# Metaformer block on one core: the scalings of the values divided eleven to five between ScalarE and GpSimd, in a new order of the mixer

## Chip, cores and metric

One core of one Trainium2 chip runs the whole program. The metric is the device time of one execution in microseconds. The engines have short names in the views: PE is TensorE (PEld its weight loads), ACT is ScalarE, DVE is VectorE, POOL is GpSimd, and SP is SyncE, which issues most transfers.

## What is computed

The input x has 32 × 16 × 16 × 192 numbers in float32: 32 batches of 16 pieces of 16 rows, 192 channels each. First a mixer is added to x, then a feed-forward part. Cut to what matters (`W_router` with `expert_bias` chooses the two experts of each row):

```python
xn  = layernorm(layernorm(x)) * gamma + beta
q, k, v = heads(relu(xn @ wq) + eps), heads(relu(xn @ wk) + eps), heads(xn @ wv)   # 12 heads of 16
kv  = einsum('bhnwd,bhnwe->bhnde', k, v)         # one 16x16 matrix per piece and head
kv  = einsum('ij,bhjde->bhide', w_piece, kv)     # every piece mixes all 16 pieces
out = einsum('bhnwd,bhnde->bhnwe', q, kv)
x   = x + out @ w_out + b_out
t   = layernorm(x)
x   = t + shared_expert(t) + top2_of_8_experts(t)   # SwiGLU experts, softmax over the two logits
```

## The kernel before

The program has two stages. **Stage A** is the mixer and the routing: 32 batches of 256 rows, two tiles (J = 2) of 128 rows each. **Stage B** is the experts: 136 tiles of routed rows and 64 of the shared expert, from about 476 us on. The change touches stage A only.

Stage A is a software pipeline of 38 steps, written out with no loop left. Every engine has a function `step_a(s)`, and the order of the calls in it is written by hand: a stage called with k works in step s on batch s + k, and a helper `reach` waits for a semaphore until the batch that it names has come. So a step holds work on seven batches, and each engine runs its own list strictly in order. What the stages do, with their lines:

- **The rows of x.** SP loads a batch of x (L454, `xin`, four buffers); the load for batch s + 2 waits for `res_ok` of batch s − 2, which is the residual of the same step, as that frees its buffer. DVE takes `statistics` (L679) and `moments` (L686), ScalarE the square root (L1010), DVE `invert` (L692, a reciprocal) and `normalise` (L700). The last 64 of the 192 channels are copied on to a second block of 128 columns by `repeat_last` on POOL (copy at L378); that completes `xn_twice`. PE turns the rows by `transpose_x` (L1085, L1086), ScalarE copies the result out of PSUM (`copy_xt`, L968) and rounds its high part (`split_x_high`, L974), DVE makes the low part (`split_x_low`, L706, tile `xl`).
- **q, k and v.** PE: `project_kv` and `project_q` (L1076). DVE maps q (`q_map`, L715) and k (`k_map`, L725), ScalarE copies v (L1005, tile `vs`).
- **The mixing of pieces.** `vs` is scaled by each of the 16 columns of `w_piece`: 16 scalings of 128 × 384 numbers per batch. POOL does the first `VX_POOL` = 6 (L588), ScalarE the other ten (L978): one, then `copy_xt` and `split_x_high`, six, then two PSUM copies, one, the root for the second norm, two. PE then runs `mix_kv` (L1119) in two halves of 96 channels, each half releasing `mix_ok[h]`; DVE masks each half to the heads (`own_heads`, L733, tile `kvbd`).
- **The output.** PE: `apply_q` (L1147) by halves; ScalarE copies (L1030, L1031); PE `transpose_o` (L1159); ScalarE and DVE split it (L998 `oh`, `split_o` L744 `ol`); PE `project_out`; DVE `residual` (L752); then the second norm: `statistics2` (L758), `moments2` (L764), ScalarE's root (L1042), `invert2` (L770), `normalise2` (L777).
- **The routing.** PE `transpose_x2` (L1167, L1168), ScalarE's copy of it (L1035, L1036, `copy_x2t` in the change), PE `route`, DVE `add_bias`, `largest`, `experts`, `one_hot` (L810, tile `hot`); POOL counts rows (`count_rows`, L385 to L394), PE `rank_rows`, DVE `add_region`, `own_ranks`, `sum_places`; POOL writes the table by four indirect transfers (`scatter`, L571 to L578).
- **The experts' weights**, a quarter of an expert per step in four kinds of part: ScalarE rounds the high half (L991), and `split_low` (L374) subtracts it, on DVE for part 2 and on POOL for parts 0, 1 and 3 (part 3 is `wd`, 128 × 576).

One bank of PSUM serves `transpose_x`, `transpose_x2` and `transpose_o` in turn: each waits until the engines have copied out what the one before left there. A scaling writes a buffer `vx` that `mix_kv` of the batch before reads, so both shares of the scalings wait for `mix_ok[1]` (POOL before its first, ScalarE before its first).

Of the kernel before, what the change touches and what calls it, by code (L numbers as in the profile page):

```python
# [21 lines left out]
P = 128  # L22
# [21 lines left out]
VX_POOL = 6  # L44
# [65 lines left out]
def metaformer(nc, x, gamma, beta, w_qkv, w_out, b_out, piece_t, wg_s, wu_s, wd_s, wg_r, wu_r, wd_r,  # L110
# [3 lines left out]
    with ExitStack() as ctx:  # L114
# [415 lines left out]
        def _(pool):  # L530
# [60 lines left out]
            def repeat_last(rows, ready, done, s, k):  # L591

                reach_alone(pool, pool_passed, (ready, s.n(k + 1)))
                copy_on(pool, rows[:, :, C:CX], rows[:, :, P:C]).then_inc(done, 1)
# [44 lines left out]
        def _(dve):  # L639
# [199 lines left out]
            def step_a(s):  # L839
                if s.number() == 0:  # L840
                    dve.wait_ge(small_in, 16 * 10)

                for k, stage in ((-3, moments2), (-3, invert2), (-3, normalise2), (-5, store_gap),
                                 (1, statistics), (-2, split_o),
                                 (1, moments), (0, q_map), (1, invert), (-4, add_bias), (-5, add_region), (1, normalise),
                                 (-4, largest), (-5, own_ranks), (-1, lambda s, k: own_heads(s, k, 0)), (-4, experts),
                                 (-5, sum_places), (0, k_map), (-1, lambda s, k: own_heads(s, k, 1)),
                                 (1, split_x_low), (-4, one_hot),
                                 (-2, residual), (-2, statistics2)):
                    if batches(s, k):  # L850
                        stage(s, k)
                    if stage is split_o:
                        for part in shared_parts(s, dve):
                            split_low(dve, dve_passed, part, 0)
                    if stage is residual and parts(s, 0) and s.slot(0, U) == 2:

                        split_low(dve, dve_passed, s, 0)
                    if stage is one_hot and batches(s, -4) and counts_late(s):
                        count_rows(dve, dve_passed, s, -4)
                        if s.number() == BATCH + 3:  # L860
                            reach_alone(dve, dve_passed, (so_far_ok, BATCH))
                            dve.tensor_copy(taken_in_all[:, :], so_far[:, BATCH % 2, :]).then_inc(total_in_ok, 1)
# [93 lines left out]
        def _(act):  # L956
# [18 lines left out]

            def scale_v(s, first, last):
# [15 lines left out]

            def step_a(s):
                if batches(s, -2):
# [4 lines left out]
                    ins.then_inc(oh_ok, 1)  # L999
                if batches(s, 0):  # L1000
# [6 lines left out]
                if batches(s, 1):  # L1007
                    reach(act, mv_ok, s.n(1 + 1))
                    reach(act, rstd_ok, s.n(1))
                    act.activation(std1[:, :], mv[:, s.slot(1, 2), :, 1], ACT.Sqrt, scale=1.0 + EPS_LN, bias=eps[:, 0:1]).then_inc(std_ok, 1)  # L1010
                if parts(s, 0):
                    split_part(s, 0)
                for part in shared_parts(s, act):
                    split_part(part, 0)
                if batches(s, 0):
# [4 lines left out]
                    scale_v(s, VX_POOL, VX_POOL + 1)  # L1020
                if batches(s, 1):
                    copy_xt(s, 1)
                    split_x_high(s, 1)
                if batches(s, 0):
                    scale_v(s, VX_POOL + 1, PIECES - 3)
                if batches(s, -1):
                    reach(act, orow_ok, s.n(-1 + 1))
                    reach(act, xt_ps_ok, at_most(s.n(1 + 1), BATCH))
                    attended = orow_ps.rearrange("p (j c) -> p j c", j=J)
                    act.activation(o_rows[:, :, 0:C], attended, ACT.Copy)  # L1030
                    act.activation(o_rows[:, :, C:CX], attended[:, :, P:C], ACT.Copy).then_inc(orow_copied, 1)  # L1031
                if batches(s, -3):
                    reach(act, x2_ps_ok, s.n(-3 + 1))
                    reach(act, xl_ok, at_most(s.n(1 + 1), BATCH))
                    act.activation(x2t[:, 0, :], xt_ps[:, 0, :], ACT.Copy)  # L1035
                    act.activation(x2t[0:CB, 1, :], xt_ps[0:CB, 1, :], ACT.Copy).then_inc(x2t_ok, 1)  # L1036
                if batches(s, 0):
                    scale_v(s, PIECES - 3, PIECES - 2)
# [4 lines left out]
                if batches(s, 0):  # L1043
                    scale_v(s, PIECES - 2, PIECES)
# [24 lines left out]
        def _(pe):  # L1069
# [38 lines left out]
            def mix_kv(s, k):  # L1108

                reach(pe, k_ok, s.n(k + 1))  # L1110
                for h in range(2):
                    reach(pe, kvbd_ok[h], s.n(k))
                reach(pe, vx_pool, s.n(k + 1))
                reach(pe, vx_act, s.n(k + 1))
                for h in range(2):
                    for j in range(J):
                        for g in range(HALF // PAIR):
                            c = slice(h * HALF + g * PAIR, h * HALF + (g + 1) * PAIR)
                            ins = pe.matmul(mix_ps[h][g * PAIR:(g + 1) * PAIR, :], ks[:, j, c], vx[:, j, :, c],  # L1119
                                            start=j == 0, stop=j == J - 1, tile_position=(0, g * PAIR))  # L1120
                    ins.then_inc(mix_ok[h], 1)
# [58 lines left out]
            def rank_rows(s, k):  # L1180
# [4 lines left out]
                reach(pe, logit_ok, at_most(s.n(k + 1), BATCH))  # L1185
# [3 lines left out]
            def step_a(s):  # L1189
                if s.number() == 0:  # L1190
                    pe.wait_ge(small_in, 16 * 10)
                for k, stage in ((0, project_kv), (-2, transpose_o), (0, project_q), (-5, rank_rows), (-4, route),
                                 (-1, mix_kv), (1, transpose_x), (-1, lambda s, k: apply_q(s, k, 0)),
# [112 lines left out]
```

## Time and profile before

| | |
|---|---|
| three runs | 1168.02, 1169.62, 1167.89 us; median 1168.02 us |
| profiled execution | 1169.01 us, of which the span in the trace is 1167.2 us |
| mean granted clock of TensorE | 0.976 |
| PE busy | 1049.5 us (90% of the span) |
| DVE busy | 833.6 us (71%) |
| POOL busy | 611.3 us (52%) |
| ACT busy | 573.8 us (49%) |

The shares are means over both stages: POOL, for one, is busy in eight tenths or more of most slices of stage A and in some five tenths of stage B. The chain that ended last runs through PE nearly all the way (PE 55%, 3% of issue, all else 1% or less), which tells little of stage A, where PE has short waits in every step. So what is read there is the spacing of like instructions in successive steps, and what ended the waits.

### The profile page before, as it was taken

How to read it: one execution, taken by the hardware profiler on the slowest of the kernel's cores; microseconds unless marked ns; L12 is line 12 of the kernel's file. 1: busy time of each engine (PE TensorE's matmuls, PEld its weight loads, DVE VectorE, ACT ScalarE, POOL GpSimd, SP SyncE). 2: the span in 40 equal slices, each digit the busy share in tenths (PEclk: the TensorE clock that was granted, in tenths of full speed). 3: DMA queues.
4: the chain of work that ended last, by engine and by line, in shares of the span. 5: the costliest groups of instructions: out<-in, count | busy, mean ns of one | idle time of the engine just before them, and what ended most of it. 6: DMA issues, size and time to landing. Idle time of an engine off the chain costs nothing.

```text
span 1167.2 us, 31379 instructions
## 1 busy us (share of the span) xinstructions
PE 1049.5 (90%) x8681; PEld 911.0 (78%) x8682; DVE 833.6 (71%) x2261; ACT 573.8 (49%) x1378; POOL 611.3 (52%) x904
## 2 busy tenths in 40 slices
PE   2999999999999985399999999999999999999997
PEld 2666665666666653399999999899999999999997
DVE  4688788888888778255555555555555568888888
ACT  2777776777767763133333333333333333433332
POOL 3358888888888876455555555555555530000000
PEclk9999999999999996699999999999999999999999
DMA  2442222222322222122222222222222225555554
GB/s 56 134 134 73 80 84 71 66 72 79 88 63 73 76 68 74 39 65 69 65 67 68 67 68 67 68 67 68 63 67 68 67 67 172 168 166 165 163 166 126
DMA packets 144165, 102.85 MB, mean 88 GB/s; under 512 B 62226, under 2 KB 137300, under 8 KB 144084
## 3 DMA queue, kind: packets, MB, share of 16 engines
q1 hardware_dynamic: 126932, 69.56, 22.0%
q0 software_dynamic: 17152, 32.27, 9.0%
q8 instruction: 43, 0.70, 0.2%
q14 instruction: 38, 0.31, 0.1%
HBM read 62.11 MB, written 39.65 MB: 87 GB/s over the span
## 4 chain that ended last, share of the span: by engine, by line
PE 55%; issue 3%; DMA 1%; DVE 0%; POOL 0%; ACT 0%; SPq 0%; POOLq 0%; DVEq 0%
PE bank L1076 31%; PE bank L1244 15%; PE bank L1255 6%; PE bank L1222 4%; DMA y_rows<-vx,tile_dest 1%; DMA vx<-xn_rows,tile_ids 0%; DMA vx<-xn_rows 0%; POOL table L578 0%; DVE ol L911 0%; ACT oh L1055 0%; DVE vx L936 0%; DVE vx L951 0%; DVE vx L924 0%; DVE vx L946 0%; DVE xl L915 0%
## 5 line engine op out<-in xcount | busy, mean ns | idle before, releaser
L1055 ACT ACTIVATE oh<-bank 128x384 fp32r<-128x384 f32 x200 | 98.2, 491 | 320.0 <-PE bank L1255 318.3
L626 POOL DMA_INDIRECT y_rows<-vx,tile_dest x136 | 133.7, 983 | 169.1 <-DMA y_rows<-vx,tile_dest 108.5
L978 ACT ACTIVATE vx<-vs,piece 128x384 f32<-128x384 f32 x320 | 175.0, 606 | 76.1 <-PE bank L1119 76.1
L931 DVE TENSOR_TENSOR vx<-vx,bank 128x384 f32<-128x384 f32 x200 | 110.8, 554 | 139.4 <-ACT vx L1064 119.2
L1244 PE MATMUL bank<-wd,oh 128*128 (+1 forms) x600 | 175.7, 347 | 2.4 <-DVE ol L911 2.3
L1076 PE MATMUL bank<-wa_h,xh 128*128 (+1 forms) x400 | 153.8, 384 | 26.0 <-issue 26.0
L578 POOL DMA_INDIRECT table<-ids,place x128 | 127.1, 993 | 56.3 <-issue 31.1
L619 POOL DMA_INDIRECT vx<-xn_rows,tile_ids x133 | 128.0, 963 | 48.2 <-issue 38.1
L1064 ACT ACTIVATE vx<-bank 128x384 f32<-128x384 f32 x200 | 98.3, 492 | 99.7 <-PE bank L1076 99.7
L911 DVE TENSOR_TENSOR ol<-bank,oh 128x384 fp32r<-128x384 f32 x200 | 111.5, 557 | 42.7 <-ACT oh L1055 40.0
L946 DVE TENSOR_REDUCE vx<-bank 128x192 f32<-128x384 f32 x200 | 111.4, 557 | 38.7 <-PE bank L1244 38.7
L588 POOL TENSOR_SCALAR vx<-vs,piece 128x384 f32<-128x384 f32 x192 | 128.4, 686 | 15.4 <-PE bank L1119 15.4
L1076 PE MATMUL bank<-wa_h,xl 128*128 (+1 forms) x400 | 136.1, 340 | 0.0
L1076 PE MATMUL bank<-wa_l,xh 128*128 (+1 forms) x400 | 135.9, 340 | 0.0
L1076 PE MATMUL bank<-wb,xl 128*128 (+1 forms) x400 | 135.8, 339 | 0.0
L1076 PE MATMUL bank<-wb,xh 128*128 (+1 forms) x400 | 135.6, 339 | 0.0
L1119 PE MATMUL bank<-vx,ks 128*32 128x512 f32 x768 | 118.0, 603 | 0.0
L733 DVE TENSOR_TENSOR kvbd<-bank,own_head 96x1536 f32<-96x1536 f32 x64 | 111.4, 1740 | 3.6 <-PE bank L1119 3.6
L1076 PEld LDWEIGHTS bank<-wa_h,xh 128*128 128x128 f32 x400 | 76.0, 190 | 33.7 <-issue 33.7
L1244 PEld LDWEIGHTS bank<-wd,oh 128*128 128x128 f32 x600 | 98.3, 191 | 3.2 <-DVE ol L911 3.2
L1222 PE MATMUL bank<-ident,vx 128*128 128x128 f32 x400 | 77.3, 275 | 24.4 <-DMA vx<-xn_rows,tile_ids 22.2
L1255 PE MATMUL bank<-ident,vx 128*128 128x128 f32 x600 | 97.9, 272 | 0.0
(192 smaller groups left out, 2275.1 us busy)
## 6 DMA issues: line engine op xcount, KB each, us to landing
vx<-y_rows SPq DMA_DIRECT2D x64, 192.0 KB, 2.5
vx<-xn_rows SPq DMA_DIRECT2D x64, 128.0 KB, 2.2
xin<-in_x_dram SPq DMA_DIRECT2D x32, 192.0 KB, 2.5
res_rows<-res SPq DMA_DIRECT2D x32, 192.0 KB, 2.7
xn_rows<-xn SPq DMA_DIRECT2D x32, 192.0 KB
xin<-res_rows SPq DMA_DIRECT2D x64, 96.0 KB, 2.1
out_dram<-vx SPq DMA_DIRECT2D x64, 96.0 KB, 1.7
table<-fill SPq DMA_DIRECT2D x5, 832.0 KB, 5.0
```

What stands on the lines that cost most here:

```text
L578: pool.indirect_dma_start(table, bass.IndirectOffsetOnAxis(ap=place[:, slot, m:m + 1], axis=0), ids[:, slot, j, c, :].bitcast(U32), None). ...
L588: ins = pool.tensor_scalar(vx[:, :, i, :], vs[:, :, :], piece[:, i:i + 1], 1.0, ALU.mult, ALU.mult)
L619: pool.indirect_dma_start(xg[:, slot, :], None, xn2_rows, bass.IndirectOffsetOnAxis(ap=tile_ids[:, slot:slot + 1], axis=0)).then_inc(xg_in ...
L626: pool.indirect_dma_start(y_rows, bass.IndirectOffsetOnAxis(ap=tile_dest[:, slot:slot + 1], axis=0), yo[:, slot, :], None).then_inc(y_put[ ...
L733: dve.tensor_tensor(kvbd[:, h, :, :].rearrange("p i (g c) -> p i g c", c=PAIR), mix_ps[h][0:HALF, :].rearrange("p (i c) -> p i c", c=PAIR) ...
L911: dve.tensor_tensor(hl[:, :], h_ps[:, 0:FC * P], hh[:, :].bitcast(F32), ALU.subtract).then_inc(b_hl, 1)
L978: ins = act.activation(vx[:, :, i, :], vs[:, :, :], ACT.Copy, scale=piece[:, i:i + 1])
L1076: ins = pe.matmul(out, left, right, start=n == 0, stop=n == len(terms) - 1)
L1119: ins = pe.matmul(mix_ps[h][g * PAIR:(g + 1) * PAIR, :], ks[:, j, c], vx[:, j, :, c], start=j == 0, stop=j == J - 1, tile_position=(0, g * ...
L1222: ins = pe.transpose(bank[0][:, h * P:(h + 1) * P], xg[:, slot, h * P:(h + 1) * P], ident[:, :])
L1244: ins = pe.matmul(y[:, 0:parts * C], left[:, f * P:(f + 1) * P], wd[:, one, f, 0:parts, :].rearrange("p o n c -> p (o n c)"), start=n == 0 ...
L1255: ins = pe.transpose(h_ps[:, r], hid[:, slot, r], ident[:, :])
```

## The change

`VX_POOL` goes from 6 to 5: POOL does five scalings of a batch and ScalarE eleven. POOL loses two more pieces of work: the copy of the last 64 channels (`repeat_last`) goes to ScalarE, where it stands ahead of `copy_xt`, and part 3 of the weight split goes to DVE, right behind `residual`. And the order of the stages in a step is written anew on PE, DVE and ScalarE:

```diff
-VX_POOL = 6
+VX_POOL = 5
...
             def step_a(s):      # POOL
-                if batches(s, 1):
-                    repeat_last(xn, xn_ok, xn_twice, s, 1)
                 if batches(s, 0):
                     scale_v(s, 0)
-                if parts(s, 0) and s.slot(0, U) != 2:
+                if parts(s, 0) and s.slot(0, U) < 2:
                     split_low(pool, pool_passed, s, 0)
...
             def step_a(s):      # DVE
+                for k, stage in ((-3, moments2), (1, statistics), (1, moments), (-3, invert2), (-3, normalise2), (-5, store_gap),
...
-                    if stage is residual and parts(s, 0) and s.slot(0, U) == 2:
+                    if stage is residual and parts(s, 0) and s.slot(0, U) >= 2:
                         split_low(dve, dve_passed, s, 0)
...
             def step_a(s):      # ScalarE, behind oh, the first norm's root, vs and split_part
+                if batches(s, 1):
+                    reach(act, xn_ok, s.n(1 + 1))
+                    act.activation(xn[:, :, C:CX], xn[:, :, P:C], ACT.Copy).then_inc(xn_twice, 1)
+                    copy_xt(s, 1)
+                    split_x_high(s, 1)
                 if batches(s, 0):
                     reach(act, v_ok, s.n(0 + 1))
                     reach(act, mix_ok[1], s.n(0))
...
-                    scale_v(s, VX_POOL, VX_POOL + 1)
+                    scale_v(s, VX_POOL, VX_POOL + 5)
+                if batches(s, -3):
+                    copy_x2t(s, -3)
+                if batches(s, -1):
+                    copy_attended(s, -1)
                 if batches(s, 0):
-                    scale_v(s, PIECES - 3, PIECES - 2)
+                    scale_v(s, VX_POOL + 5, VX_POOL + 7)
...
-                    scale_v(s, PIECES - 2, PIECES)
+                    scale_v(s, VX_POOL + 7, PIECES)
...
-            def mix_kv(s, k):
+            def mix_kv(s, k, h):
                 reach(pe, k_ok, s.n(k + 1))
-                for h in range(2):
-                    reach(pe, kvbd_ok[h], s.n(k))
+                reach(pe, kvbd_ok[h], s.n(k))
...
             def route(s, k):
                 reach(pe, x2t_ok, s.n(k + 1))
+                reach(pe, rank_ok, s.n(k - 1))
...
             def rank_rows(s, k):
-                reach(pe, logit_ok, at_most(s.n(k + 1), BATCH))
+                reach(pe, logit_ok, at_most(s.n(k + 1 + 1), BATCH))
...
             def step_a(s):      # PE
+                for k, stage in ((0, project_kv), (-2, transpose_o), (0, project_q), (-4, route),
+                                 (-1, lambda s, k: mix_kv(s, k, 0)), (1, transpose_x), (-5, rank_rows), (-1, lambda s, k: mix_kv(s, k, 1)),
...
```

The moved instructions stand in these pieces of the engines' orders (rows that bear on nothing are left out). In the first, PE's order from `rank_rows` or `route` to the first `apply_q` before the change:

```order
L1076 MATMUL bank<-taken_b,before 128x16 [waits res_ok,logit_ok,rank_ok,so_far_ok]
L1076 MATMUL bank<-router_w,xt 128x8 [waits res_ok,x2t_ok]
L1119 MATMUL bank<-vx,ks 32x512 [waits vx_pool,kvbd_ok1,vx_act,kvbd_ok0,k_ok]
L1119 MATMUL bank<-vx,ks 32x512 x11
L1085 MATMUL bank<-ident,xn 128x128 [waits x2t_ok,ol_ok,xn_twice]
L1086 MATMUL bank<-ident,xn 128x128
L1147 MATMUL bank<-kvbd,qs 32x96 [waits kvbd_ok0,orow_copied,q_ok]
```

The same piece of PE's order in the changed kernel:

```order
L1078 MATMUL bank<-router_w,xt 128x8 [waits res_ok,rank_ok,x2t_ok]
L1119 MATMUL bank<-vx,ks 32x512 [waits vx_pool,vx_act,kvbd_ok0,k_ok]
L1119 MATMUL bank<-vx,ks 32x512 x5
L1087 MATMUL bank<-ident,xn 128x128 [waits x2t_ok,ol_ok,xn_twice]
L1088 MATMUL bank<-ident,xn 128x128
L1078 MATMUL bank<-taken_b,before 128x16 [waits res_ok,logit_ok,rank_ok,so_far_ok]
L1119 MATMUL bank<-vx,ks 32x512 [waits vx_pool,vx_act,kvbd_ok1,k_ok]
L1119 MATMUL bank<-vx,ks 32x512 x5
L1147 MATMUL bank<-kvbd,qs 32x96 [waits kvbd_ok0,orow_copied,q_ok]
```

`transpose_x` (tiles ident and xn) stood behind both halves of `mix_kv` (tiles vx and ks) and now stands between them, with `rank_rows` (taken_b, so_far_b) behind it.

DVE's order from the second norm's statistics to `q_map`, before the change (bn and mv on `xin` belong to the next batch's first norm, those on `res` to the second norm):

```order
L758 BN_STATS bn<-res 128x6 [waits mv2_ok,res_ok]
L764 BN_AGGR mv<-bn 128x2 [waits bn2_ok]
L770 RECIPROCAL rstd<-std 128x2 [waits xn2_ok,std2_ok]
L777 TENSOR_SCALAR xn<-res,mv,rstd 128x192 [waits x2_ps_ok,xn2_out,rstd2_ok]
L804 TENSOR_TENSOR second<-top 128x2 [waits top_ok]
L679 BN_STATS bn<-xin 128x6 [waits mv_ok,x_in2]
L744 TENSOR_TENSOR ol<-bank,oh 128x256 [waits proj_ok,oh_ok]
L686 BN_AGGR mv<-bn 128x2 [waits xn_ok,bn_ok]
L715 TENSOR_SCALAR qs<-bank 96x2x16x8 [waits orow_ok,q_ps_ok]
```

The same in the changed kernel, down to `split_o`:

```order
L751 BN_STATS bn<-res 128x6 [waits mv2_ok,res_ok]
L757 BN_AGGR mv<-bn 128x2 [waits bn2_ok]
L672 BN_STATS bn<-xin 128x6 [waits mv_ok,x_in2]
L679 BN_AGGR mv<-bn 128x2 [waits xn_ok,bn_ok]
L763 RECIPROCAL rstd<-std 128x2 [waits xn2_ok,std2_ok]
L770 TENSOR_SCALAR xn<-res,mv,rstd 128x192 [waits x2_ps_ok,xn2_out,rstd2_ok]
L797 TENSOR_TENSOR second<-top 128x2 [waits top_ok]
L708 TENSOR_SCALAR qs<-bank 96x2x16x8 [waits orow_ok,q_ps_ok]
L685 RECIPROCAL rstd<-std 128x2 [waits xn_ok,std_ok]
L693 TENSOR_SCALAR xn<-xin,mv,rstd 128x192 [waits o_ps_ok,xt_ps_ok,rstd_ok]
L737 TENSOR_TENSOR ol<-bank,oh 128x256 [waits proj_ok,oh_ok]
```

`statistics` and `moments` of the next batch's x, which wait for its load (`x_in2`), moved ahead of `invert2` and `normalise2`, and `q_map`, `invert` and `normalise` moved ahead of `split_o` (tile ol).

DVE's order from the first `own_heads` to `residual` before the change (without the smaller routing stages):

```order
L733 TENSOR_TENSOR kvbd<-bank,own_head 96x1536 [waits orow_ok,mix_ok0]
L798 MAX_INDEX top_i<-top,logit 128x8 [waits hot_ok,top_ok]
L836 TENSOR_REDUCE place_f<-hot_rank 128x4 [waits place_ok,hot_rank_ok]
L725 TENSOR_SCALAR ks<-bank 128x192 [waits mix_ok1,v_ok]
L733 TENSOR_TENSOR kvbd<-bank,own_head 96x1536 [waits orow_ok,mix_ok1]
L706 TENSOR_TENSOR xl<-xt,xh 128x512 [waits xh_ok]
L810 TENSOR_TENSOR hot<-iota_e,top_i 128x32 [waits taken_ok,places_ok,top_i_ok]
L752 TENSOR_TENSOR res<-xin,bank 128x384 [waits xn2_ok,res_out,proj_ok]
```

The same in the changed kernel:

```order
L726 TENSOR_TENSOR kvbd<-bank,own_head 96x1536 [waits orow_ok,mix_ok0]
L813 TENSOR_TENSOR rank<-bank,region_e 128x16 [waits hot_rank_ok,logit_ps_ok,rank_ps_ok]
L791 MAX_INDEX top_i<-top,logit 128x8 [waits hot_ok,top_ok]
L821 TENSOR_TENSOR hot_rank<-hot,rank 128x16 [waits places_ok,rank_ok]
L829 TENSOR_REDUCE place_f<-hot_rank 128x4 [waits place_ok,hot_rank_ok]
L726 TENSOR_TENSOR kvbd<-bank,own_head 96x1536 [waits orow_ok,mix_ok1]
L699 TENSOR_TENSOR xl<-xt,xh 128x512 [waits xh_ok]
L718 TENSOR_SCALAR ks<-bank 128x192 [waits mix_ok1,v_ok]
L803 TENSOR_TENSOR hot<-iota_e,top_i 128x32 [waits taken_ok,places_ok,top_i_ok]
L745 TENSOR_TENSOR res<-xin,bank 128x384 [waits xn2_ok,res_out,proj_ok]
```

`k_map` (tile ks) moved from ahead of the second `own_heads` to behind `split_x_low` (tile xl), and `one_hot` (tile hot) now stands behind `k_map`.

## Rows read from the trace of the kernel before

**Rows 1.** Waits, 52 to 419 us: engine, line, releaser: us in total, times, longest.

```profile
ACT vx L978 <- PE bank L1119: 67.4, 28, 2.7
...
PE bank L1159 <- ACT xt L1036: 18.1, 27, 0.7
...
PE bank L1085 <- POOL xn L378: 7.3, 13, 0.8
```

**Rows 2.** Timeline of PE: start, us, engine, line; `project_kv` of four batches, first and last of 28 steps.

```profile
52.10 0.44 PE L1076 MATMUL bank<-qa_h,xh 128*128 128x384 f32 x1
...
260.95 0.44 PE L1076 MATMUL bank<-qa_h,xh 128*128 128x384 f32 x1
...
273.83 0.44 PE L1076 MATMUL bank<-qa_h,xh 128*128 128x384 f32 x1
...
419.04 0.44 PE L1076 MATMUL bank<-qa_h,xh 128*128 128x384 f32 x1
```

**Rows 3.** Timeline of PE, a step: `mix_kv` (both halves), `transpose_x`, first `apply_q`.

```profile
266.35 3.63 PE L1119 MATMUL bank<-vx,ks 128*32 128x512 f32 x24
...
269.92 0.33 PE L1085 MATMUL bank<-ident,xn 128*128 128x128 f32 x1
...
270.50 0.87 PE L1147 MATMUL bank<-kvbd,qs 96*32 96x96 f32 x32
```

**Rows 4.** Timeline of DVE around the same step, a turn of its work.

```profile
268.37 1.74 DVE L733 TENSOR_TENSOR kvbd<-bank,own_head 96x1536 f32<-96x1536 f32 x1
...
270.40 0.60 DVE L725 TENSOR_SCALAR ks<-bank 128x192 f32<-128x192 f32 x2
...
270.93 1.74 DVE L733 TENSOR_TENSOR kvbd<-bank,own_head 96x1536 f32<-96x1536 f32 x1
...
272.60 0.67 DVE L706 TENSOR_TENSOR xl<-xt,xh 128x512 fp32r<-128x512 f32 x1
...
273.20 0.17 DVE L810 TENSOR_TENSOR hot<-iota_e,top_i 128x32 f32<-128x32 f32 x1
...
273.30 0.54 DVE L752 TENSOR_TENSOR res<-xin,bank 128x384 f32<-128x384 f32 x1
...
273.87 0.62 DVE L758 BATCH_NORM_STATS2 bn<-res 128x6 f32<-128x192 f32 x2
...
274.52 0.25 DVE L764 BATCH_NORM_AGGREGATE mv<-bn 128x2 f32<-128x6 f32 x2
...
278.68 0.75 DVE L744 TENSOR_TENSOR ol<-bank,oh 128x256 fp32r<-128x256 f32 x2
...
279.50 0.71 DVE L715 TENSOR_SCALAR qs<-bank 96x256 f32<-96x256 f32 x2
...
280.14 0.15 DVE L692 RECIPROCAL rstd<-std 128x2 f32<-128x2 f32 x1
...
280.37 0.65 DVE L700 TENSOR_SCALAR xn<-xin,mv,rstd 128x192 f32<-128x192 f32 x2
```

**Rows 5.** SP: the load of x of that step; then all loads of L454.

```profile
273.86 0.33 SPq L454 DMA_DIRECT2D xin<-in_x_dram  x1
...
DMA to landing us min/median/max: 2.3/2.5/4.7
```

**Rows 6.** Timeline of ACT, the same step.

```profile
272.21 3.13 ACT L978 ACTIVATE vx<-vs,piece 128x384 f32<-128x384 f32 x6
...
275.62 0.26 ACT L1031 ACTIVATE xn<-bank 128x128 f32<-128x128 f32 x1
```

**Rows 7.** Timeline of POOL: a wide weight split; six scalings with nothing beside them.

```profile
274.36 1.43 POOL L374 TENSOR_TENSOR wd<-raw,wd 128x576 fp32r<-128x576 f32 x1
...
428.27 3.41 POOL L588 TENSOR_SCALAR vx<-vs,piece 128x384 f32<-128x384 f32 x6 [1.24 <-PE bank L1119]
```

**Rows 8.** Timelines of DVE and POOL, the next step: two operations that met.

```profile
286.91 1.47 DVE L810 TENSOR_TENSOR hot<-iota_e,top_i 128x32 f32<-128x32 f32 x1
...
287.33 1.00 POOL L374 TENSOR_TENSOR wa_l<-raw,wa_h 128x384 fp32r<-128x384 f32 x1
```

More of the change, by code:

```diff
@@ L841, in step_a @@
                     dve.wait_ge(small_in, 16 * 10)
[L843 to L848, printed above, removed]
+                for k, stage in ((-3, moments2), (1, statistics), (1, moments), (-3, invert2), (-3, normalise2), (-5, store_gap),
+                                 (0, q_map), (1, invert), (1, normalise), (-2, split_o), (-4, add_bias),
+                                 (-4, largest), (-1, lambda s, k: own_heads(s, k, 0)), (-5, add_region), (-4, experts),
+                                 (-5, own_ranks), (-5, sum_places), (-1, lambda s, k: own_heads(s, k, 1)),
+                                 (1, split_x_low), (0, k_map), (-4, one_hot),
                                  (-2, residual), (-2, statistics2)):
@@ L974, in split_x_high, with spread1 @@
                 act.activation(xh[:, :, :], xt[:, :, :], ACT.Copy).then_inc(xh_ok, 1)
+            def spread1(s, k):
+                reach(act, mv_ok, s.n(k + 1))
+                reach(act, rstd_ok, s.n(k))
+                act.activation(std1[:, :], mv[:, s.slot(k, 2), :, 1], ACT.Sqrt, scale=1.0 + EPS_LN, bias=eps[:, 0:1]).then_inc(std_ok, 1)
             def scale_v(s, first, last):
@@ L991, in split_part, with copy_attended, copy_x2t @@
                 act.activation(high, src, ACT.Copy).then_inc(high_ok, 1)
+            def copy_attended(s, k):
+                reach(act, orow_ok, s.n(k + 1))
+                reach(act, xt_ps_ok, at_most(s.n(k + 2 + 1), BATCH))
+                attended = orow_ps.rearrange("p (j c) -> p j c", j=J)
+                act.activation(o_rows[:, :, 0:C], attended, ACT.Copy)
+                act.activation(o_rows[:, :, C:CX], attended[:, :, P:C], ACT.Copy).then_inc(orow_copied, 1)
+            def copy_x2t(s, k):
+                reach(act, x2_ps_ok, s.n(k + 1))
+                reach(act, xl_ok, at_most(s.n(k + 4 + 1), BATCH))
+                act.activation(x2t[:, 0, :], xt_ps[:, 0, :], ACT.Copy)
+                act.activation(x2t[0:CB, 1, :], xt_ps[0:CB, 1, :], ACT.Copy).then_inc(x2t_ok, 1)
             def step_a(s):
@@ L999, in step_a @@
                     ins.then_inc(oh_ok, 1)
+                if batches(s, 1):
+                    spread1(s, 1)
                 if batches(s, 0):
@@ L1006, in step_a @@
                     ins.then_inc(v_ok, 1)
[L1007 to L1010, printed above, removed]
                 if parts(s, 0):
@@ L1014, in step_a @@
                     split_part(part, 0)
+                if batches(s, 1):
+                    reach(act, xn_ok, s.n(1 + 1))
+                    act.activation(xn[:, :, C:CX], xn[:, :, P:C], ACT.Copy).then_inc(xn_twice, 1)
+                    copy_xt(s, 1)
+                    split_x_high(s, 1)
                 if batches(s, 0):
@@ L1106, in project_q @@
                 ins.then_inc(q_ps_ok, 1)
-            def mix_kv(s, k):
+            def mix_kv(s, k, h):
                 reach(pe, k_ok, s.n(k + 1))
-                for h in range(2):
-                    reach(pe, kvbd_ok[h], s.n(k))
+                reach(pe, kvbd_ok[h], s.n(k))
                 reach(pe, vx_pool, s.n(k + 1))
                 reach(pe, vx_act, s.n(k + 1))
[L1115 to L1121, printed above, removed]
+                for j in range(J):
+                    for g in range(HALF // PAIR):
+                        c = slice(h * HALF + g * PAIR, h * HALF + (g + 1) * PAIR)
+                        ins = pe.matmul(mix_ps[h][g * PAIR:(g + 1) * PAIR, :], ks[:, j, c], vx[:, j, :, c],
+                                        start=j == 0, stop=j == J - 1, tile_position=(0, g * PAIR))
+                ins.then_inc(mix_ok[h], 1)
             def project_out(s, k):
@@ L1191, in step_a @@
                     pe.wait_ge(small_in, 16 * 10)
-                for k, stage in ((0, project_kv), (-2, transpose_o), (0, project_q), (-5, rank_rows), (-4, route),
-                                 (-1, mix_kv), (1, transpose_x), (-1, lambda s, k: apply_q(s, k, 0)),
+                for k, stage in ((0, project_kv), (-2, transpose_o), (0, project_q), (-4, route),
+                                 (-1, lambda s, k: mix_kv(s, k, 0)), (1, transpose_x), (-5, rank_rows), (-1, lambda s, k: mix_kv(s, k, 1)),
+                                 (-1, lambda s, k: apply_q(s, k, 0)),
                                  (-2, project_out), (-3, transpose_x2), (-1, lambda s, k: apply_q(s, k, 1))):
```

19 lines of the change are left out of this document (removed).

## The prediction

> **What bounds the kernel now.** I read the page first, then the spacing of like instructions, then the waits, then one step of each engine. The change touches stage A alone, so only its steps count. Two rows give their pace: `project_kv` of batch 3 starts at 52.10 and that of batch 31 at 419.04, 28 steps in 366.94 us, 13.10 us a step [rows 2]. The waits of that stretch say what holds PE [rows 1]. `transpose_o` waits for ScalarE's copy of the turned second norm (L1036) 18.1 us in 27 times, .67 us in nearly every step: the three transposes take turns in one bank, and a turn of the bank is longer than PE's other work. `transpose_x` waits for GpSimd's copy of the last channels (L378) 7.3 us in 13 times, .56 us in about every second step: GpSimd comes late there. A step without that second wait is the one from 260.95 to 273.83, 12.88 us [rows 2]; the others make up the 13.10. Without both waits PE would need 13.10 − (18.1 + 7.3)/28 = 12.2 us. ScalarE is no bound: it waits 67.4 us for the mixing, 2.4 us a step, before its first scaling [rows 1].
>
> **The change part by part.**
>
> *GpSimd* loses in each step one scaling, 3.41/6 = .57 us, the channel copy, which I bound by ScalarE's copy of as many numbers, .26 us, and by a scaling of three times the width, .57; and in one step of four the 1.43 us of the wide weight split, .36 a step [rows 6, 7]. That is 1.2 us or more a step, over twice the wait of .56, which therefore goes. Nothing else on GpSimd's list grows.
>
> *ScalarE* gains one scaling, (3.13 − .62)/5 = .50 us if the sixth of its rows is as long as one alone (.62, an estimate from the six in 3.13), and the channel copy, .26 [rows 6]. The .77 a step lies in its 2.4 us of waiting; were that cover gone it would cost 28 × .77 = 21.6 us. Its copy L1036 moves from behind seven scalings and two other copies to behind five scalings, so the wait of `transpose_o` should go as well.
>
> *DVE* gains the wide split in one step of four. Its nearest row is `xl`, .67 us for 512 columns, so about .75 for 576 [rows 4]. It follows the residual, while the load of x is under way (below), so I cost it at nothing; the cover is the load's 2.5 us of landing, against .75 + .65 + .25 for split, statistics and moments. If the load came to be hidden, the split would cost .75/4 = .19 a step.
>
> *What is late next.* The residual frees the buffer into which the next load of x goes, so SP issues that load straight behind it: residual at 273.30, load at 273.86 [rows 4, 5]. Before, `statistics` of that batch stood behind the second norm and did not meet the landing. Now it stands directly behind `moments2`, and everything on DVE is queued behind it: the second norm, `q_map`, the first norm, `split_o`. So a ring closes that a step can't be shorter than. I add it from start to start in the step shown. Residual to load, .56; landing, median 2.5 [rows 4, 5]. Then DVE: statistics .65 and moments .25 (the second norm's rows, same shape), reciprocal .23, `normalise2` .65 (taken as `normalise`), `q_map` .64, reciprocal .23, `normalise` .65, `split_o` .75 [rows 4]. Then PE: four transposes .58 (269.92 to 270.50), which now stand between the halves of `mix_kv`, and the second half with its hand-over to `own_heads`, for which I take the first half's 268.37 − 266.35 = 2.02 [rows 3, 4]. Then DVE again: `own_heads` 1.67, `xl` .60, `k_map` .53, `hot` .10, and the next residual [rows 4]. The sum is 3.06 + 4.05 + 2.60 + 2.90 = 12.61 us.
>
> *Meetings with GpSimd.* After the mixing, `xl` and `hot` run while GpSimd scales or splits. In the step shown `xl` took .67 and `hot` .17 with GpSimd scaling until 274.36 [rows 4, 7]. In the next step `hot` took 1.47 and ended (288.38) just behind a weight split of GpSimd (288.33) that had begun .42 after it [rows 8]. So a meeting costs between nothing and 1.47 − .17 = 1.3 us for `hot`. I take .1 a step, near the lower end: in the new order the five scalings (2.84 us) start on the same event as `own_heads`, and `hot` comes 1.67 + .60 + .53 = 2.80 us later, ahead of the split. So **12.7 us a step**, 12.55 to 12.85.
>
> *The rest of the span.* In the first three steps, where all waits for ScalarE's scalings of the first batches, each has one scaling more, three times .50: +1.5 us; no row settles it, so 0 to 3, the upper end for as much again in the last steps. Stage B has the same instructions: nothing.
>
> *Sum.* 28 × 12.7 = 355.6, against 366.9: −11.3; +1.5: −9.8 us. The profiled execution took 1169.01, so 1159.2; the median of the runs is 1.0 below the profiled one, so **1158.2 us**. With 12.55 to 12.85 and 0 to 3 it is 1152.5 to 1163.9.
>
> **Rivals.**
>
> *A, slower: `hot` loses the port in every step.* If GpSimd is a little late, or its scalings a little faster, `hot` falls behind the next GpSimd operation: behind a split in two steps of four (1.3 us each), behind a last scaling in the other two (.57 each), .93 a step [rows 7, 8]. All of it lies in the ring: 12.61 + .93 = 13.54, 28 × .44 = +12.3, +1.5: 1182.8 profiled, **1182**. It turns slower where the meetings cost over .44 a step. For it: 2.80 against 2.84 us is no margin. Against it: after a split on time `hot` gets in first, and in the steps of parts 2 and 3 GpSimd has no split left.
> The Trainium skill (SBUF — State Buffer, Who interferes with whom) says that a DVE instruction with two inputs in SBUF contends with a GpSimd instruction that reads SBUF, that the lock is exclusive and that the first to issue holds it for its whole instruction. The trace agrees in the step of [rows 8] that `hot` got through only when GpSimd's split had ended, 288.38 against 288.33; there the operation that the trace has starting second went first, which the sentence on issue does not give. By that rule alone the change, which gives DVE one more such instruction and puts `xl` and `hot` beside the scalings, would go the way of A.
>
> *B: only GpSimd's relief counts.* The bank's turn stays, as now in the steps without GpSimd's wait: 12.88 a step, 28 × .22 = −6.2, +1.5: 1164.3 profiled, **1163**. For it: such steps exist [rows 2]. Against: L1036 moves ahead on ScalarE.
>
> *C: no change.* The loads of x land later in the new order, say 2.9 us, since they then meet other transfers: 12.7 + .4 = 13.1 a step, +1.5 for the first steps, 1170.5 or less profiled, **1169.5**. For it: the slowest of them took 4.7 [rows 5]. Against: the queue has no more to carry.
>
> *D: the ring does not bind*, because the load is issued earlier than I think or DVE gains slack: PE's 12.2 a step, 28 × .9 = −25.3, +1.5: 1145.2 profiled, **1144**.
>
> That the change would not do what its words say is out: the orders show the moves.
>
> **How the numbers follow.** The forecast has .60, A .15, B .11, C .09, D .05. The range runs from 1152, the lower end of the forecast, to 1170, which takes in B and C; it leaves out A and D, .20. About .2% (2.3 us) is what a measurement of this kernel tells from no change; faster by more are the forecast, B and D, .76; the same is C, .09; slower is A, .15.
>
> **What would show it.** Right: 28 steps in 354 to 358 us; the waits of `transpose_o` and `transpose_x` for L1036 and the copy of channels gone or under 3 us each; a new wait of DVE's `statistics` for the load of x in nearly every step, 1 us or more; GpSimd with idle time before its scalings. Wrong: `hot` over 1 us in half of the steps (A), `transpose_o` still waiting .6 for ScalarE (B), a landing median near 2.9 (C), no wait of `statistics` for the load (D), or ScalarE waiting for nothing, which I have excluded.

## The result and the profile after

The changed kernel takes 1174.74 us (median of 6 runs, 1170.25 to 1179.02) against 1168.62 us before (6 runs, 1167.89 to 1169.62): a ratio of 1.0053, 95% interval 1.0028 to 1.0079. It is slower by half a per cent; the forecast was 1158.2. The profiled execution took 1175.82 us, 6.8 more than the one before. All ratios here are of runs within 1.5% of the fastest run of their kernel; one version alone has others.

| part of the profiled execution | forecast | measured |
|---|---|---|
| 28 steps, batch 3 to 31 | −11.3 us (12.7 a step) | +2.8 us (13.20 a step) |
| up to batch 3 | +1.5 | +2.2 |
| last steps and stage B | 0 | +1.8 |
| sum | −9.8 | +6.8 |

The steps are read as in [rows 2], from PE's `project_kv` of batches 3 and 31 (start, duration, engine, line): 369.71 us, 13.20 each.

```profile
54.30 0.41 PE L1078 MATMUL bank<-qa_h,xh 128*128 128x384 f32 x1 [0.31 <-DVE ks L718]
...
424.01 0.42 PE L1078 MATMUL bank<-qa_h,xh 128*128 128x384 f32 x1
```

The waits of the changed kernel from 52 to 420 us answer to [rows 1] (engine and line that waited, what it waited for, us in total, times, longest):

```profile
POOL vx L588 <- PE bank L1119: 58.6, 27, 9.2
...
DVE bn L672 <- DMA xin<-in_x_dram: 41.7, 28, 3.2
...
PE bank L1087 <- ACT xn L1026: 26.7, 24, 2.3
...
ACT vx L976 <- PE bank L1119: 9.1, 27, 1.9
ACT wb L989 <- DMA raw<-in_wu_r_dram: 8.5, 7, 1.9
```

The reader is to see three things. What the change was to remove is gone: `transpose_o` has no row any more (18.1 us before), and GpSimd waits 58.6 us before its scalings. In its place DVE's `statistics` (L672) waits in every one of the 28 steps for the load of x, and PE's `transpose_x` (L1087) waits 26.7 us, where it was 7.3, for the copy of the channels, now ScalarE's (L1026). And ScalarE's wait for the mixing falls from 67.4 us to 9.1, while it now waits in every fourth step for the widest part of the experts' weights (L989, `wb`; this is not the `wd` whose split was moved).

The ring of the prediction is there. From 27 turns in the trace, each cut at the starts of the same instructions:

| piece of the ring, us | forecast | median | mean |
|---|---|---|---|
| residual to the load's issue | .56 | .57 | .57 |
| load's issue to `statistics` | 2.50 | 2.62 | 2.83 |
| `statistics` to `normalise` | 2.65 | 2.50 | 2.55 |
| `normalise` to second `own_heads` | 4.00 | 4.03 | 4.22 |
| second `own_heads` to `xl` | 1.67 | 1.68 | 1.68 |
| `xl` to the next residual | 1.23 | 1.25 | 1.39 |
| sum (before rounding) | 12.61 | 12.64 | 13.23 |

**The medians add up to the forecast within .03, and the means to about what a step takes.** In the medians two errors cancel: the load is .12 longer than forecast, and the way from `statistics` to `normalise` .15 shorter. The difference of .59 between means and medians has three places: the load (+.21), the way from `normalise` to `own_heads` (+.19), and the end with `xl`, `k_map` and `hot` (+.14); the other .05 lies between `statistics` and `normalise`. The first two are tails: a few late turns, which in a closed ring are hardly made up for.

The load's tail is new. From issue to landing, in the 28 steps of the kernel before:

```profile
DMA to landing us min/median/max: 2.3/2.5/3.0
```

and of the changed kernel:

```profile
DMA to landing us min/median/max: 2.4/2.6/4.2
```

The 4.7 of [rows 5] belongs to a load at 30.44 us, ahead of these steps.

One late turn shows how a tail grows. Timelines of DVE, SP and PE of the changed kernel (start, duration, engine, line, what it waited for in brackets):

```profile
381.87 0.54 DVE L745 TENSOR_TENSOR res<-xin,bank 128x384 f32<-128x384 f32 x1
...
382.43 0.33 SPq L454 DMA_DIRECT2D xin<-in_x_dram  x1
...
386.68 0.62 DVE L672 BATCH_NORM_STATS2 bn<-xin 128x6 f32<-128x192 f32 x2 [2.79 <-DMA xin<-in_x_dram]
...
390.60 0.30 PE L1087 MATMUL bank<-ident,xn 128*128 128x128 f32 x1 [2.29 <-ACT xn L1026]
...
391.19 2.78 PE L1119 MATMUL bank<-vx,ks 128*32 128x512 f32 x9
...
393.75 1.01 PE L1119 MATMUL bank<-vx,ks 128*32 128x512 f32 x3
394.83 1.75 DVE L726 TENSOR_TENSOR kvbd<-bank,own_head 96x1536 f32<-96x1536 f32 x1 [1.58 <-PE bank L1119]
```

The load is issued at 382.43 and DVE gets on at 386.68, 4.25 later instead of 2.5. PE then stands still for 2.29 us, and the next half of `mix_kv`, twelve matmuls that take 1.92 us in other steps, takes 3.57 (391.19 to 394.76). The windows of that stretch say why (us, busy time of PE, PEld, DVE, ACT, POOL with the count of instructions, PE's granted clock, share and rate of the transfers):

```profile
388.00:391.00 3.00, 0.71 (x7) 0.43 (x5) 2.93 (x14) 1.07 (x4) 2.39 (x3) 1.00 0.36 96
391.00:395.00 4.00, 4.00 (x39) 1.33 (x40) 2.38 (x10) 1.76 (x4) 0.49 (x2) 0.57 0.01 2
395.00:399.00 4.00, 4.00 (x74) 3.50 (x64) 3.97 (x8) 4.00 (x10) 4.00 (x6) 1.00 0.02 4
```

In the 3 us before, PE was busy for .71; then its clock is at the lower of its levels, 1.2 of 2.4 GHz, for most of 4 us (0.57 in the mean), and back at 1.00 after. So 1.7 us of late landing became a step of 15.90 us, 2.7 over the mean. It is the one fall of the clock in the 28 steps of this profile: behind PE's other long waits, of 1.86, 1.99 and 2.20 us, it stayed at 1.00.

The second place, in a step of the part `wb`. Timelines of ScalarE and PE:

```profile
202.80 0.84 ACT L989 ACTIVATE wb<-raw 128x768 fp32r<-128x768 f32 x1 [1.86 <-DMA raw<-in_wu_r_dram]
...
203.55 0.29 ACT L1026 ACTIVATE xn<-xn 128x128 f32<-128x128 f32 x1
...
203.90 0.33 PE L1087 MATMUL bank<-ident,xn 128*128 128x128 f32 x1 [1.86 <-ACT xn L1026]
```

ScalarE stands 1.86 us before the rounding of a weight part that the experts need only in stage B, and the copy of the channels, for which PE waits, is queued behind it. Over 27 turns the way from `normalise` to `own_heads` takes 5.1 us more than its median: the seven turns of `wb` bring 3.4 of it, and the one with the lower clock 1.6.

The third place is small, and no tail: `hot` takes .51 us in nine of 26 turns and .17 to .20 in the others. Groups of DVE's `xl` and `hot` from 52 to 419 us (count, busy time, mean ns of one, idle time before), of the kernel before:

```profile
L706 DVE TENSOR_TENSOR xl<-xt,xh 128x512 fp32r<-128x512 f32 x28 | 22.6, 807 | 3.6 <-ACT xh L974 3.0
...
L810 DVE TENSOR_TENSOR hot<-iota_e,top_i 128x32 f32<-128x32 f32 x27 | 15.1, 558 | 0.0
```

and of the changed kernel:

```profile
L699 DVE TENSOR_TENSOR xl<-xt,xh 128x512 fp32r<-128x512 f32 x28 | 19.7, 704 | 0.0
...
L803 DVE TENSOR_TENSOR hot<-iota_e,top_i 128x32 f32<-128x32 f32 x26 | 7.8, 302 | 0.0
```

The two together, with what they wait for GpSimd, fell from 37.7 us to 27.5. Rival A did not come.

### The profile page after: what moved, and what is told of

It is laid out like the page before. It is cut to its first block, busy times and chain, and to the rows that moved or that the text cites. A ratio compares the mean times of both kernels' runs of the same rounds, so it can differ in the third digit from the quotient of the medians.

```text
span 1174.0 us, 31441 instructions
## 1 busy us (share of the span) xinstructions
PE 1045.0 (89%) x8681; PEld 918.9 (78%) x8682; DVE 839.3 (71%) x2269; ACT 603.2 (51%) x1442; POOL 589.1 (50%) x832
## 4 chain that ended last, share of the span: by engine, by line
PE 54%; issue 3%; DMA 1%; DVE 0%; POOL 0%; ACT 0%; SPq 0%; POOLq 0%; DVEq 0%
PE bank L1078 30%; PE bank L1246 14%; PE bank L1257 5%; PE bank L1224 4%; DMA y_rows<-vx,tile_dest 1%; DMA vx<-xn_rows,tile_ids 0%; DMA vx<-xn_rows 0%; POOL table L578 0%; DVE ol L903 0%; ACT oh L1057 0%; DVE vx L928 0%; DVE vx L943 0%; DVE vx L916 0%; DVE vx L938 0%; DVE xl L907 0%
## 5 line engine op out<-in xcount | busy, mean ns | idle before, releaser
L976 ACT ACTIVATE vx<-vs,piece 128x384 f32<-128x384 f32 x352 | 188.0, 606 | 12.5 <-PE bank L1119 12.5
L1119 PE MATMUL bank<-vx,ks 128*32 128x512 f32 x768 | 126.7, 615 | 9.1 <-ACT vx L976 9.1
L726 DVE TENSOR_TENSOR kvbd<-bank,own_head 96x1536 f32<-96x1536 f32 x64 | 111.7, 1745 | 12.3 <-PE bank L1119 12.2
```

Of the source, the lines that this page charges most:

```text
L726: dve.tensor_tensor(kvbd[:, h, :, :].rearrange("p i (g c) -> p i g c", c=PAIR), mix_ps[h][0:HALF, :].rearrange("p (i c) -> p i c", c=PAIR) ...
```

## The experiments

Theory 1 was that the ring through the load of x is what the changed kernel costs; theory 2, that it is ScalarE's wait for weights ahead of the copy of the channels; theory 3, that it is meetings at the port. All ratios are to the kernel before.

**x_early.** A fifth buffer for x; the residual is written in place, so that the load of batch s + 2 waits for a buffer that came free a step ago. The lines that matter, the ends of long ones left out:

```diff
-                    reach(sp, res_ok, s.n(2 - 4 + 1))
-                    sp.dma_start(xin[:, s.slot(2, 4), :]
+                    reach(sp, xn2_ok, s.n(2 - 5 + 1))
+                    reach(sp, res_out, 16 * (s.number() + 2 - 5 + 1))
+                    sp.dma_start(xin[:, (s.number() + 2) % 5, :]
...
-                dve.tensor_tensor(res[:, :], xin[:, s.slot(k, 4), :], proj_ps, ALU.add)
+                dve.tensor_tensor(xin[:, (s.number() + k) % 5, :], xin[:, (s.number() + k) % 5, :], proj_ps, ALU.add)
...
```

> The changed kernel with a fifth buffer for x (the residual is written in place, so the buffer of the sum is saved), so that a load is issued nearly a step earlier. Theory 1 (the ring through the load of x is the cost: statistics waits 41.7 us in 28 steps for it, mean 2.83 us from the load's issue to the statistics against the 2.5 I took): the wait goes, the step falls from 13.20 to PE's 12.2 or the next ring, 12.2 to 12.6, so 17 to 28 us less, 1147 to 1158. Theory 2 (the late landing of the experts' weights ahead of ScalarE's copy of the channels): the second rounds keep their outliers, less than 8 us gained, above 1166. Theory 3 (meetings of DVE and GpSimd at the one-hot): no more than 4 us gained.

Measured: 1162.84 us, 0.9956 (0.9943 to 0.9969), 11.9 us under the changed kernel and under the kernel before too. DVE's wait for the load has no row any more. `project_kv` of batches 3 and 31:

```profile
56.43 0.41 PE L1078 MATMUL bank<-qa_h,xh 128*128 128x384 f32 x1
...
413.88 0.44 PE L1078 MATMUL bank<-qa_h,xh 128*128 128x384 f32 x1
```

357.45 us, 12.77 a step, .44 less. Theory 1 holds in kind; 12.2 to 12.6 was too much to expect, since the weights' wait is left and, once, a long `xl` (below).

**b_x_early.** The same edit in the kernel before.

> The kernel before with the fifth buffer for x. There nothing waits for the load of x, so by theory 1 no change: 1166 to 1170. If an earlier load helps in itself (fewer transfers at one time), 1163 or less, and what x_early won over the changed kernel would not be the ring.

Measured: 1168.21 us, 0.9999 (0.9990 to 1.0007). The fifth buffer in itself is worth nothing; it is worth 11.9 us only where the order has put the load into the ring.

**a_x_late and b_x_late.** SP issues the load behind the store of the residual, in the changed kernel and in the kernel before (ends of lines left out).

```diff
+                if batches(s, -2):
+                    reach(sp, res_ok, s.n(-2 + 1))
+                    sp.dma_start(batch_rows(res_rows, s, -2), res[:, :]
                 if batches(s, 2):
                     reach(sp, res_ok, s.n(2 - 4 + 1))
                     sp.dma_start(xin[:, s.slot(2, 4), :]
...
-                if batches(s, -2):
-                    reach(sp, res_ok, s.n(-2 + 1))
-                    sp.dma_start(batch_rows(res_rows, s, -2), res[:, :]
...
```

> The changed kernel with SP's load of x issued behind the store of the residual and no longer ahead of it, which puts it .4 to .6 us later (SP's store is busy .44 to .62). Theory 1 (what the load's landing is late, the ring is late, one for one, as nothing catches up): 28 steps of .4 to .6 us, and some more as the store's bytes go first: 11 to 30 us slower than the changed kernel, 1186 to 1205. If the ring were not through the load, or had slack: 1172 to 1177.

> The same exchange in the kernel before. There the statistics start 3.77 us (mean) behind the load's issue and nothing waits for the landing (2.5), so by theory 1 no more than 3 us: 1167 to 1172. If later loads cost as much here, it is not the ring but the transfers that cost: 1180 or more.

Measured: in the changed kernel 1183.26 us, 1.0140 (1.0118 to 1.0161), 8.5 us more; in the kernel before 1169.65 us, 1.0012 (1.0003 to 1.0021), 1 us more. From the trace of the first:

```profile
55.90 0.42 PE L1078 MATMUL bank<-qa_h,xh 128*128 128x384 f32 x1
...
434.27 0.42 PE L1078 MATMUL bank<-qa_h,xh 128*128 128x384 f32 x1
```

378.37 us, 13.51 a step, .31 more; the load is issued .96 behind the residual instead of .57, .39 later. So four fifths of the delay come out at the end, a little less than one for one, and 8.5 us miss the expected 11. The kernel before passes none of it on to its steps (13.12).

**stats_late.** The changed kernel with the second norm ahead of the next batch's statistics again.

```diff
-((-3, moments2), (1, statistics), (1, moments), (-3, invert2), (-3, normalise2), (-5, store_gap),
+((-3, moments2), (-3, invert2), (-3, normalise2), (1, statistics), (1, moments), (-5, store_gap),
```

> The changed kernel with the second norm (invert2, normalise2) ahead of statistics and moments of the next x again, all else as changed. Theory 1: the second norm's .9 us is done while the load is under way, so the ring is .7 to .9 us shorter, 12.3 to 12.6 a step: 17 to 25 us less, 1150 to 1158. If the second norm's root on ScalarE comes later than the load (its wait was 2.5 at most before), less than 5 us. Theories 2 and 3: no change, 1172 to 1177.

Measured: 1167.51 us, 0.9990 (0.9981 to 0.9998), 7.2 us under the changed kernel, less than half of what was expected. The wait for the load falls to 6.0 us in 10 times, and many steps take 12.04 to 12.54. Others take 12.8 to 15.5: the wait for the weights is 9.9 us in 7 times, up to 2.4, one `xl` took 3.47, and the clock fell three times between 250 and 370 us. The expectation again summed a step without its late ones.

**split_late.** The changed kernel with ScalarE's rounding of weights behind the rounding of x.

```diff
-                if parts(s, 0):
-                    split_part(s, 0)
...
                 if batches(s, 1):
...
                     act.activation(xn[:, :, C:CX], xn[:, :, P:C], ACT.Copy).then_inc(xn_twice, 1)
                     copy_xt(s, 1)
                     split_x_high(s, 1)
+                if parts(s, 0):
+                    split_part(s, 0)
...
```

> The changed kernel with ScalarE's rounding of the experts' weights behind the rounding of x (split_x_high) and no longer ahead of the copy of the channels. Theory 1: only the steps with a late weight landing gain, 8.5 us of waits in 7 steps of which some 5 lie in the ring, and the .5 to .8 us of the rounding in each step was off the ring: 3 to 6 us less, about 1170. Theory 2: the whole excess of 13.20 over 12.6 goes, 15 us or more less, 1160 or below. Theory 3: nothing, 1174.

Measured: 1171.71 us, 1.0029 (1.0012 to 1.0045); its interval overlaps that of the changed kernel, so alone the edit shows nothing certain. DVE still waits 40.3 us for the load, and PE 22.8 us for the copy of the channels.

**x_early_split_late.** Both edits.

> The first two edits together. Theory 1: what x_early gives and 1 to 4 us more, 1145 to 1155. If the two waits lie on different rings, the gains add up; if PE's 12.2 binds already with x_early, the second adds nothing. Theory 3: 1170 or more.

Measured: **1157.34 us, 0.9906 (0.9892 to 0.9920)**, the fastest version, 5.5 us under x_early alone, and with intervals apart. So with the load out of the ring the rounding's place does count. `project_kv` of batches 3 and 31:

```profile
53.07 0.41 PE L1078 MATMUL bank<-qa_h,xh 128*128 128x384 f32 x1 [0.28 <-DVE ks L718]
...
406.90 0.44 PE L1078 MATMUL bank<-qa_h,xh 128*128 128x384 f32 x1
```

12.64 a step. Most steps take 12.03 to 12.42, in which PE has no wait of its own to speak of; one in four takes 13.1 to 13.2, and two in a row took 14.76 and 14.53. There the port decided. Timelines of DVE and GpSimd:

```profile
238.31 2.83 POOL L588 TENSOR_SCALAR vx<-vs,piece 128x384 f32<-128x384 f32 x5
239.19 3.46 DVE L699 TENSOR_TENSOR xl<-xt,xh 128x512 fp32r<-128x512 f32 x1
241.12 0.98 POOL L373 TENSOR_TENSOR wa_l<-raw,wa_h 128x384 fp32r<-128x384 f32 x1
```

GpSimd's scalings had begun .88 before `xl`; `xl` ended at 242.65, .55 behind the end of the split (242.10): it did its .68 of work when GpSimd had done all of its own.

**b_five.** The kernel before with `VX_POOL` = 5 and nothing else, so the division of the change without its order.

> The kernel before with the one number changed, five scalings on GpSimd and eleven on ScalarE, in the old order. If GpSimd's relief is what counts: the wait for its copy of the channels (7.3 us) goes, 1160 to 1163. If the bank's turn bounds: the scaling added to ScalarE stands ahead of its copy of the turned second norm, which makes the turn .5 us longer in each of 28 steps, at most 14 us, less what GpSimd gives back: 1168 to 1182.

Measured: 1174.55 us, 1.0054 (1.0041 to 1.0067), 13.32 a step: nearly all its steps take 13.37, which is the 12.88 of the step without GpSimd's wait and the .50 of one scaling. Its waits from 52 to 415 us:

```profile
PE bank L1159 <- ACT xt L1036: 30.5, 26, 1.2
```

In the old order the eleventh scaling stands in the bank's turn ahead of L1036, and what GpSimd gave back did not cover it. The second of the two expectations came true.

**a_six.** The changed kernel with `VX_POOL` = 6.

> The changed kernel with six scalings on GpSimd again and ten on ScalarE. Theory 1 (the ring through the load of x): neither engine is on the ring, so 1171 to 1177 as the changed kernel, unless GpSimd comes late enough that its scalings stand ahead of the low part of x at the port (as in x_early_split_late_six, where that operation took over 3 us in 11 steps); then 2.8 us for each such step. If the division eleven to five were what made the change slow, 1165 or less.

Measured: 1180.12 us, 1.0085 (1.0060 to 1.0110); the interval overlaps that of the changed kernel, and the sign speaks for five. It lies over the 1171 to 1177 expected; its trace has one `xl` of 4.12 us, the exception that was named, and the lower clock four times between 100 and 300 us, which was not.

**x_early_split_late_six.** The fastest version with `VX_POOL` = 6.

> The changed kernel with both edits and six scalings on GpSimd again, ten on ScalarE. In x_early_split_late three steps of four take 12.03 to 12.42, PE's own work, and one 13.17, in which the mixing waits for ScalarE's scalings (6.4 us in 8 times). If ScalarE's eleven are what holds that step, it shortens by .5: 3 to 7 us faster, 1150 to 1154. If GpSimd becomes late in turn, slower: 1158 to 1165.

Measured: 1186.00 us in the median of ten runs (1169.09 to 1198.98); the ratio of the five up to 1184.93 is 1.0092 (1.0059 to 1.0125). Expected were 1150 to 1154, or 1158 to 1165 with GpSimd late; it is past both. One step of it, DVE and GpSimd:

```profile
403.83 3.39 POOL L588 TENSOR_SCALAR vx<-vs,piece 128x384 f32<-128x384 f32 x6
403.93 4.79 DVE L699 TENSOR_TENSOR xl<-xt,xh 128x512 fp32r<-128x512 f32 x1
407.20 0.98 POOL L373 TENSOR_TENSOR wa_l<-raw,wa_h 128x384 fp32r<-128x384 f32 x1
```

GpSimd, late with its transfers, began .10 before `xl`, and `xl` waited for six scalings and a split. From 52 to 419 us `xl` took 3.2 to 4.8 us in seven turns and 1.6 to 2.2 in four, 50.3 us in 27 against 19.7 in 28 in the changed kernel. This is rival A's mechanism, on `xl` instead of `hot`, in a ring short enough for it. So five scalings on GpSimd do count in this ring, and here by who comes first at the port.

**a_repeat_pool.** The changed kernel with the copy of the channels on GpSimd, ahead of its scalings.

> The changed kernel with the copy of the last channels on GpSimd again, ahead of its scalings. If ScalarE's copy, which stands behind its rounding of the weights, is what makes the ring late: 3 to 8 us faster, 1167 to 1172. If GpSimd, which has four indirect transfers to issue ahead of it, comes later than ScalarE: slower, 1178 to 1195. Theory 1 alone: 1172 to 1177.

Measured: 1252.57 us, 1.0718 (1.0704 to 1.0732), far beyond either case. Timelines of DVE and GpSimd:

```profile
214.91 0.67 DVE L700 TENSOR_SCALAR xn<-xin,mv,rstd 128x192 f32<-128x192 f32 x2
...
217.34 0.96 POOL L578 DMA_INDIRECT table<-ids,place  x1 [0.30 <-issue]
218.34 0.32 POOL L378 TENSOR_SCALAR xn<-xn 128x128 f32<-128x128 f32 x1
```

The rows are ready at 215.6, and the .32 us copy comes at 218.34, behind four transfers that GpSimd issues 1.27 apart. In the new order those lie in the ring too, and nearly all steps take 14.2 to 17.3; PE waits 60.9 us for the copy from 52 to 420 us, and the lower clock comes back in 17 places. The move of the copy to ScalarE is the part of the change that the new order cannot do without.

**a_wd_pool.** The changed kernel with the wide weight split on GpSimd again.

> The changed kernel with the split of the down weights (part 3, 128 x 576) on GpSimd again. Theory 1: on DVE it ran while the load of x was under way (.75 us of the 2.8), so nothing is gained: 1172 to 1177; a GpSimd that is late in the following step may cost a few us. If that split is on the ring, 7 x .75 = 5 us faster, 1168 to 1171.

Measured: 1172.39 us, 1.0033 (1.0021 to 1.0044), which overlaps the changed kernel's interval: no effect that can be told, as expected of work that lies beside the landing.

## Why the prediction was wrong

- **GpSimd's relief: right.** It has 58.6 us of idle time before its scalings, and the channels' copy no longer waits for it. But the sign that `transpose_x` would wait under 3 us for that copy failed: PE waits 26.7 us for it, as the copy now stands in the ring, behind the load.
- **The bank's turn: right.** `transpose_o` waits no more. b_five shows that the order did it, not the division.
- **The ring through the load: right, and its pieces nearly**, 12.64 in sum of medians (by luck in part, as two errors cancel), and DVE's wait in every step. x_early against b_x_early shows that it is the load's place and not the load: 11.9 us against nothing.
- **The term that failed: the landing of 2.5, taken from the median of [rows 5]**, and with it the step of 12.7 and its range of 12.55 to 12.85. From the load's issue to `statistics` the ring took 2.83 in the mean, .33 more, which is the largest part of the .5 between 12.7 and 13.20. Nor would the old mean have helped: worked out from the landings in the trace it is 2.54 in the kernel before (2 of 28 over 3 us, none over 3.04). It is 2.81 in the changed one (6 of 27 over 3 us): the landing itself became later in the new order. Rival C named this with 2.9, at .09; it should have had more, though its sign, a median near 2.9, did not come (2.6). Why the landing became later stays open; the last section has what the traces show.
- **The cover of ScalarE: wrong in one place.** I set its .77 of new work against its 2.4 us of waiting and asked what it adds, but not what stands ahead of the moved copy on its queue. The rounding of the weights does, with a landing of its own. Before, ScalarE waited for `wb` only .8 us in two times; now it is 8.5 in seven. That is most of the +.22 a step over the forecast between `normalise` and `own_heads`, the rest being mainly the clock: split_late on top of x_early took 5.5 us off.
- **Missing altogether: that a late step can cost twice.** After one long wait of PE its clock fell, which a sum at 1.00 has no term for. In the changed kernel's profile this is 1.6 us of the 14 that the steps missed by, so it explains little there; stats_late, a_six and x_early_split_late_six have three, four and seven falls between 60 and 420 us, and a_repeat_pool 17. All of these falls come behind long waits of PE, but not each long wait brings one. The kernel before, whose longest stop there is .8 us, has no fall. That the two slowest of the changed kernel's six runs (1178 and 1179 us) had a mean granted clock of .969 and the two fastest (1170 and 1172 us) .974 and .975 goes with it, but no trace of these runs is there to show it.
- **The meetings: right in size**, .1 forecast, and 1.39 measured in that piece against 1.23 without them; no reason for the loss. The rule of the port decided only where the ring got shorter.
- The first steps took +2.2 (0 to 3 given). The +1.8 behind batch 31 stays unexplained: from that `project_kv` to the end the kernel before takes 748.2 us, the changed one 750.0, and its variants 745.9 to 749.9.

## What to carry to other kernels

When a change closes a ring through a transfer, the mean of the landing counts and not its median, and it is the landing in the new order: here the old mean of 2.54 would have mended the sum by .04 of .5. So give such a term a range of its own, or take it out of the ring. Ask of every instruction that moves to another engine what stands ahead of it on that queue and what that waits for. A re-ordering that frees every engine it was aimed at can still lose to the one wait that it uncovers, and here a fifth buffer and one stage moved turned +0.5% into −0.9%.

## What the runs showed of the hardware

**Late landings go with the loading of instructions.** In the changed kernel the transfers of two windows of 4 us, each from the issue of a load of x on (queue and kind: packets, MB, share of the engines; then issue, KB, us to landing). One on time:

```profile
q1 hardware_dynamic: 645, 0.66, 56.9%
...
xin<-in_x_dram SPq DMA_DIRECT2D x1, 192.0 KB, 2.5
```

and one late:

```profile
q1 hardware_dynamic: 338, 0.47, 42.5%
q8 instruction: 1, 0.02, 2.5%
...
xin<-in_x_dram SPq DMA_DIRECT2D x1, 192.0 KB, 3.9
```

The late one has a packet of the queue of instructions beside it, which took 1.59 us; fifteen of the load's sixteen parts were there after 2.55 us, and the last after 3.89. Of the eleven loads between 260 and 400 us all five that took over 3 us had such a packet begin .83 to 1.15 us behind their issue, and one of the six on time had (a packet of half the size). The late ones stand at the same batches in several variants: the load of batch 21 took 3.89 us in the changed kernel, 4.41 in split_late, 4.45 in a_six and 4.48 in stats_late, as a cause in the program's own place would make it. Over all 28 steps, eleven loads had such a packet begin .4 to 1.2 behind their issue and took 3.26 in the mean, and the other seventeen took 2.49, none over 2.62. In the kernel before only three had one (2.51, 3.03 and 3.04), and the other 25 took 2.50. So the growth of the mean lies in these loads, and the new order has more of them, with as many such packets in all (56 against 57). No run took the loading of instructions away, so that it is the cause is argued and not shown.

**The port was held for a run of instructions.** The Trainium skill (SBUF — State Buffer, Who interferes with whom) has it that the first to issue holds the shared port for its whole instruction while the other is blocked. The trace agrees here on who goes first, other than in [rows 8]. But the `xl` of x_early_split_late_six that came .10 behind GpSimd waited for seven instructions of it in a row (4.79 us, of which .68 is its own); the eleven that came .10 or .11 behind its first scaling took 1.6 to 4.8 us, so the run that they waited for was not always so long. In the changed kernel an `xl` that began .01 to .04 ahead of GpSimd's third scaling made that one wait (1.09 us instead of .58). Where the two start on one event, a tenth of a microsecond decides over one to four.
